# Loading the output matrix and two matrices of the first expert one stage earlier

**Profiler page.** How to read it: one execution, slowest core, us unless ns; L and a number is a source line. 1 busy time by engine, 2 the same in 40 slices (tenths; PEclk the granted TensorE clock), 3 DMA queues, 4 the chain that set the end, 5 groups by cost and what they waited for, 6 DMA issues and landing times. The chain is left out here.

```text
span 1954.4 us, 30523 instructions
## 1 busy us (share of the span) xinstructions
PE 1748.9 (89%) x10240; PEld 1254.8 (64%) x10241; DVE 1011.8 (52%) x2245; ACT 753.6 (39%) x1378; POOL 625.7 (32%) x590
## 2 busy tenths in 40 slices
PE   6999997997899999999999585999999999999960
PEld 5888876995444444444443364778787787878750
DVE  5656655234776776776760376433424324141428
ACT  3222224331346555655656333333424324141410
POOL 2511122231256666666667355000000000000015
PEclk9999998997789999999999787999999999999995
DMA  6222224674022132122000675414134134040028
GB/s 217 77 76 102 76 76 143 206 234 131 17 76 63 28 87 61 29 87 61 20 12 6 215 244 187 153 35 160 61 128 161 49 145 161 27 166 27 33 82 283
DMA packets 120144, 205.26 MB, mean 105 GB/s; under 512 B 17368, under 2 KB 50904, under 8 KB 119928
## 3 DMA queue, kind: packets, MB, share of 16 engines
q1 hardware_dynamic: 90608, 120.13, 19.4%
q0 software_dynamic: 22656, 71.99, 10.3%
q10 hardware_dynamic: 6792, 12.06, 1.7%
HBM read 135.82 MB, written 68.16 MB: 104 GB/s over the span
## 5 line engine op out<-in xcount | busy, mean ns | idle before, releaser
L1342 POOL TENSOR_TENSOR sa_pair_sum<-sa_probs 128x512 f32<-128x512 f32 (+1 forms) x320 | 367.7, 1171 | 206.8 <-ACT sa_probs L1314 205.4
L1314 ACT ACTIVATE sa_probs<-sa_psS 128x512 f32<-128x512 f32 (+1 forms) x640 | 323.3, 562 | 270.8 <-PE sa_psS L1262 136.5
L1245 PE MATMUL sa_psM<-stack_k,stack_q 96*128 96x512 f32 (+3 forms) x640 | 277.0, 448 | 18.9 <-DVE sa_piece_max L1376 7.8
L1376 DVE TENSOR_REDUCE sa_piece_max<-sa_psM 128x1 f32<-128x512 f32 x384 | 249.0, 681 | 83.3 <-PE sa_psM L1245 82.7
L1262 PE MATMUL sa_psS<-stack_q,stack_k 97*128 97x512 f32 (+1 forms) x640 | 250.4, 400 | 8.9 <-DMA stack_q<-sa_shift 6.6
L1245 PEld LDWEIGHTS sa_psM<-stack_k,stack_q 96*128 96x128 f32 x640 | 128.7, 204 | 129.8 <-DVE sa_piece_max L1376 52.6
L2099 DVE TENSOR_TENSOR ex_inner<-ex_gate,ex_psU 128x512 f32<-128x512 f32 x72 | 49.3, 686 | 249.5 <-PE ex_psU L186 249.5
L1944 POOL DMA_DIRECT2D raw_g<-L_ffn_WgT_in x7 | 5.3, 762 | 456.8 <-DVE ex_lo_g L2089 456.8
L1283 PE MATMUL sa_psO<-sa_probs,sa_v 128*32 128x512 f32 (+1 forms) x1280 | 148.4, 583 | 3.1 <-ACT sa_values L1321 2.6
L1372 DVE CUSTOM_DVE_ANT_0 sa_masked<-sa_psM,mask 128x128 bf16<-128x128 f32 (+3 forms) x256 | 121.1, 480 | 53.2 <-PE sa_psM L1245 50.1
L1262 PEld LDWEIGHTS sa_psS<-stack_q,stack_k 97*128 97x128 f32 x640 | 124.0, 195 | 38.2 <-ACT sa_probs L1314 14.8
(11 more groups left out here) (257 smaller groups left out, 3455.5 us busy)
## 6 DMA issues: line engine op xcount, KB each, us to landing
raw_g<-L_ffn_WgT_in POOLq DMA_DIRECT2D x8, 2048.0 KB
raw_u<-L_ffn_WuT_in POOLq DMA_DIRECT2D x8, 2048.0 KB
raw_d<-L_ffn_WdT_in POOLq DMA_DIRECT2D x8, 2048.0 KB
ex_x<-rows_dram SPq DMA_DIRECT2D x44, 256.0 KB, 2.6
outs_dram<-la_zeros SPq DMA_DIRECT2D x8, 1280.0 KB, 5.5
outs_dram<-ex_y ACTq DMA_DIRECT2D x36, 256.0 KB, 2.0
stack_k<-k_hi_dram SPq DMA_DIRECT2D x48, 128.0 KB
stack_q<-q_hi_dram SPq DMA_DIRECT2D x96, 64.0 KB
```

The costliest lines, as they stand in the source:

```text
L1245: ins = nc.tensor.matmul(bank[:, 0:width], q_st[own][j][0:R, tile * P:(tile + 1) * P], k_st[own][j][0:R, p * QB:p * QB + width], start=Tru ...
L1314: nc.scalar.activation(probs[i % 2][j][:, r, first:QB], psS[u % NB][:, first:QB], ACT.Exp, scale=SCALE).then_inc(probs_ready, 1)
L1342: nc.gpsimd.tensor_tensor(pair_sum[i % 2][j][:, first:QB], probs[i % 2][j][:, 0, first:QB], probs[i % 2][j][:, 1, first:QB], ALU.add).then ...
L1376: nc.vector.reduce_max(piece_max[:, j, t, p:p + 1], psM[at % TAKES % NB][:, 0:width], AX_X).then_inc(max_taken, 1)
```

**Starting point.**

| what | value |
|---|---|
| time, median of 3 runs | 1953.09 us (1952.02 to 1957.26) |
| the profiled execution: time, span | 1956.13 us, 1954.4 us |
| PE busy, share of the span | 1748.9 us, 89% |
| DVE, ACT, POOL busy | 1011.8, 753.6, 625.7 us |
| last hT store of softmax attention issued | 1090.04 us |
| first DMA of routing issued | 1094.41 us |
| first DMA of the experts' stage issued | 1216.13 us |

**Reference program.**

```python
# x: 2048 tokens x 512
x = layernorm(x + linear_attention(x))                    # 16 heads of 32, chunks of 128
xn = rmsnorm(x, w_ln1); q, k, v = xn @ Wq.T, xn @ Wk.T, xn @ Wv.T
h = softmax(causal(q k^T / sqrt(32))) @ v                 # 16 heads
x2 = x + h @ Wo.T
xn = rmsnorm(x2, w_ln2)
logits = xn @ Wr.T                                        # 8 experts, the best 2 of each token
y = sum over the 2: p_e * (silu(xn @ Wg[e].T) * (xn @ Wu[e].T)) @ Wd[e].T
out = layernorm(x + x2 + y)
```

**Change tried.** The stacks of set 0 and the tiles `raw_g`, `raw_u`, `wo`, `wo_hi`, `wo_lo` now share the same SBUF (8 x 8 KB a partition for either). In the last group of softmax attention, at the start of pairs 1 to 12, ScalarE issues one DMA each: four quarters of Wo, four of the first expert's Wg, four of its Wu. At the start of pairs 16 to 19 ScalarE and VectorE split one quarter of Wo each time. Routing no longer loads or splits Wo and loads Wd alone. To keep within the number of semaphores, the first loads of the stacks of the query blocks 1 to 3 signal one semaphore for four heads in place of one for each.

```diff
     def place_stacks(self, nc, ctx):
-        self.q_st = [self.stacks(nc, ctx, "q0"), None]
-        self.k_st = [self.stacks(nc, ctx, "k0"), None]
+        with ExitStack() as stacks:
+            self.q_st = [self.stacks(nc, stacks, "q0"), None]
+            self.k_st = [self.stacks(nc, stacks, "k0"), None]
+        self.place_after_stacks(nc, ctx)
...
-        self.first_loaded = [[self.semaphore(nc, f"first_loaded{c}{j}") for j in range(HG)] for c in range(NQ)]
+        self.first_loaded = [[self.semaphore(nc, f"first_loaded0{j}") for j in range(HG)]]
+        self.first_loaded += [[self.semaphore(nc, f"first_loaded{c}")] * HG for c in range(1, NQ)]
...
+    def load_ahead(self, eng, n, loaded):
+        if n < KT:
+            eng.dma_start(self.wo[:, n, :], self.ins["L0_ffn_WoT"][n * P:(n + 1) * P, :]).then_inc(loaded, 16)
+            return
+        m, k = (n - KT) // KT, (n - KT) % KT
+        to, of = expert_matrix(self, ("L0_ffn_WgT", "L0_ffn_WuT")[m], m, 0)
+        eng.dma_start(to[:, k], of[:, k]).then_inc(loaded, 16)
...
 # softmax_plan
+        if last and 1 <= p <= 3 * KT:
+            plan.append(("ahead", p - 1))
+        if last and 4 * KT <= p < 5 * KT:
+            plan.append(("split", p - 4 * KT))
...
 # softmax_attention, ScalarE
+                        elif item[0] == "ahead":
+                            reach(act, scores_done, n, UNITS, 0)
+                            g.load_ahead(act, item[1], wo_loaded if item[1] < KT else raw_ahead)
+                        elif item[0] == "split":
+                            act.wait_ge(wo_loaded, 16 * KT)
+                            nc.scalar.copy(g.wo_hi[:, item[1], :], g.wo[:, item[1], :]).then_inc(wo_hi_ready, 1)
...
 # softmax_attention, VectorE
+                        elif kind == "split":
+                            dve.wait_ge(wo_hi_ready, q + 1)
+                            nc.vector.tensor_tensor(g.wo_lo[:, q, :], g.wo[:, q, :], g.wo_hi[:, q, :].bitcast(F32),
+                                                    ALU.subtract).then_inc(wo_lo_ready, 1)
...
 # route, SyncE
-                for k in range(KT):
-                    sp.dma_start(wo[:, k, :], g.ins["L0_ffn_WoT"][k * P:(k + 1) * P, :]).then_inc(wo_loaded[k], 16)
                 load(0, 0)
...
 # route, ScalarE
-                for k in range(KT):
-                    act.wait_ge(wo_loaded[k], 16)
-                    nc.scalar.copy(wo_hi[:, k, :], wo[:, k, :]).then_inc(wo_hi_ready, 1)
                 split(0, 0)
...
 # route, GpSimd
-                for n, name in enumerate(("L0_ffn_WgT", "L0_ffn_WuT", "L0_ffn_WdT")):
-                    pool.dma_start(*expert_matrix(g, name, n, 0)).then_inc(g.raw_loaded[n], 16)
+                pool.dma_start(*expert_matrix(g, "L0_ffn_WdT", 2, 0)).then_inc(g.raw_loaded[2], 16)
```

More of the change, by code:

```diff
@@ L149, in place_experts, with place_after_stacks @@
     def place_experts(self, nc, ctx):
-        self.raw = [ctx.enter_context(nc.sbuf_tensor(f"raw_{n}", [P, KT, FI], F32)) for n in "gud"]
+        self.raw.append(ctx.enter_context(nc.sbuf_tensor("raw_d", [P, KT, FI], F32)))
         self.raw_loaded = [self.semaphore(nc, f"raw_loaded_{n}") for n in "gud"]
+    def place_after_stacks(self, nc, ctx):
+        self.raw = [ctx.enter_context(nc.sbuf_tensor(f"raw_{n}", [P, KT, FI], F32)) for n in "gu"]
+        self.wo = ctx.enter_context(nc.sbuf_tensor("wo", [P, KT, E], F32))
+        self.wo_hi = ctx.enter_context(nc.sbuf_tensor("wo_hi", [P, KT, E], F32R))
+        self.wo_lo = ctx.enter_context(nc.sbuf_tensor("wo_lo", [P, KT, E], F32R))
+        self.spare = ctx.enter_context(nc.sbuf_tensor("spare", [P, T], F32))
+    def load_ahead(self, eng, n, loaded):
[5 more added lines that the diff above has]
+        eng.dma_start(to[:, k], of[:, k]).then_inc(loaded, 16)
     def x1_block(self, c):
@@ L1153, in softmax_attention @@
         hT_stored = [sem(f"hT_stored{b}") for b in range(2)]
+        wo_loaded = sem("wo_loaded")
+        raw_ahead = sem("raw_ahead")
+        wo_hi_ready = sem("wo_hi_ready")
+        wo_lo_ready = sem("wo_lo_ready")
         pairs = [(q, i) for q in range(NQ) for i in range(2 * q + 2)]
@@ L1239, in group @@
                                 if own == 0 and isinstance(n, int) and n == 0:
-                                    pe.wait_ge(g.first_loaded[q % NQ][j], 16 * STACK_LOADS)
+                                    pe.wait_ge(g.first_loaded[q % NQ][j], 16 * STACK_LOADS * (HG if q % NQ else 1))
                                 else:
@@ L1327, in _ @@
                 run(act, group)
+                act.wait_ge(raw_ahead, 16 * 2 * KT)
             @block.gpsimd
@@ L1396, in _ @@
                 run(dve, group)
+                dve.wait_ge(wo_lo_ready, KT)
 def route(nc, g):
@@ L1417, in route @@
         AHEAD = 2
-        wo = sb("wo", [P, KT, E])
-        wo_hi = sb("wo_hi", [P, KT, E], F32R)
-        wo_lo = sb("wo_lo", [P, KT, E], F32R)
+        wo_hi, wo_lo = g.wo_hi, g.wo_lo
         wr = sb("wr", [P, KT, NX])
@@ L1463, in route @@
         consts = sem("consts_loaded")
-        wo_loaded = [sem(f"wo_loaded{k}") for k in range(KT)]
-        wo_hi_ready = sem("wo_hi_ready")
-        wo_lo_ready = sem("wo_lo_ready")
         set_up = sem("set_up")
@@ L1620, in step @@
                     logits(n, o)
-                pe.wait_ge(wo_lo_ready, KT)
                 run(pe, front, step)
@@ L1667, in _ @@
                 nc.vector.memset(zeros[:], 0.0).then_inc(set_up, 1)
-                for k in range(KT):
-                    dve.wait_ge(wo_hi_ready, k + 1)
-                    nc.vector.tensor_tensor(wo_lo[:, k, :], wo[:, k, :], wo_hi[:, k, :].bitcast(F32), ALU.subtract).then_inc(wo_lo_ready, 1)
                 def split(n, o):
@@ L2020, in split @@
                 def split(e, n):
-                    act.wait_ge(raw_loaded[n], 16 * (e + 1))
+                    if n == 2:
+                        act.wait_ge(raw_loaded[n], 16 * (e + 1))
+                    elif not isinstance(e, int) or e:
+                        act.wait_ge(raw_loaded[n], 16 * e)
                     for k in range(PIECES):
@@ L2307, in build @@
         g = Program(nc, ctx, ins, out)
[L2308 to L2314, removed]
+        g.place_stacks(nc, ctx)
+        with ExitStack() as projections:
+            g.place_stage(nc, projections)
+            linear_attention(nc, g)
+            softmax_inputs(nc, g)
+        softmax_attention(nc, g)
         g.clear_semaphores(nc)
```

**Outcome.** About level: a run takes 0.32% less time than it did.

The changed kernel takes 1950.29 us in the median of 14 runs (1947.56 to 1957.98), the kernel before 1957.23 us in 14 runs beside it (1952.02 to 1963.16). The ratio, taken from all runs and not from the two medians, is 0.9968, with a 95% interval of 0.9955 to 0.9980: 6.3 us less, 3.9 to 8.8 at the interval's ends.

A forecast was written before the change was run, and what follows sets the result against it. At the start of routing every engine waits for transfers. Gains of 3.8 and 4.7 us, together 8.5, less 1.8 us for issues and splits, make 6.7 us less: 1946.4 us, between 1939.5 and 1953.0 us.

The forecast's parts named there:

- The start of routing: Routing's first tile takes the first Wo quarter's place, some 3.6 us after the first issue; first product 3.8 us earlier.
- The long interval between two stores: In routing, 10.70 us between stores, read as the first expert's 6 MB in the same DMA engines; 4.7 us won.
- Twelve issues on ScalarE: Last group of softmax attention: 0.44 us each, most hidden behind the maxima's products; 1.8 us charged together with the splits.
- Four splits on ScalarE: Last group of softmax attention: 0.62 us each, hidden less than the issues; 1.8 us charged for both.
- The experts' stage: The matrices are there long before the experts' stage, so nothing more is won at its start.
- The other side: 10.70 us interval stays, issues and splits all on PE's path: 7.8 less 3.8, so 1957.1 us; slower 0.09.
- the second gain: Some 30 us after routing's start: ScalarE's stall on a tile's load goes with the matrices moved, 4.7 us.

**Why the prediction was right, and where its sizes were off.**

The main cause of the 6.3 us (3.9 to 8.8) is that 5 MB of weights no longer stand ahead of and beside the loads of routing's first tiles: 1 MB of Wo on the same queue, and 4 MB of the first expert's matrices in the same DMA engines. Two stalls go, together 9.3 us in the trace, and four splits on ScalarE give 2.0 us of it back: 7.3 us by the terms that the experiments isolated, each read from one execution. The run times alone do not apportion it: with Wo alone early the ratio is 0.9974 (0.9955 to 0.9994), with the two matrices alone 0.9979 (0.9957 to 1.0000).

- **The start of routing.** Forecast: the first tile is in use 3.6 us after the stage's first issue, the first product comes 3.8 us earlier. Measured: 3.73 us and 3.71 us. With Wo alone loaded early the first product came 5.24 us after the first issue; with the two matrices alone early, 9.06 us; before, 8.93. So this gain is Wo's. It has two parts of about equal size: the tile's load was issued 1.81 us sooner on SyncE's queue, and it was in use 1.90 us sooner after its first issue (3.73 us, 5.63 before).
- **The long interval between two stores.** Forecast: it comes from the first expert's 6 MB, and falls by 4.7 us. The cause was right: with the two matrices alone loaded early the interval was 5.10 us, with Wo alone early the stall stayed (two intervals took 15.2 us, 14.8 before, 9.6 with the change). The size was off: it fell from 10.70 to 5.10, by 5.6 us. The forecast took the following interval, 5.96 us, as what a tile needs; several tiles of that loop took 5.2 us. The wait itself shrank by 3.4 us; most of the rest lay in the awaited tile's products, which ran at a granted clock of 0.50 after PE had been busy for 1.16 of 4 us. The interval also lies otherwise than the forecast read it: it ends with the store of the awaited tile itself.
- **The same DMA engines.** Before the change, a tile's load issued on SyncE's queue at 1111.93 us was not in use until 1125.65 us, 13.7 us later, with the matrices issued on GpSimd's queue 6.6 to 8.2 us ahead of it. The DMA engines were full until 1130 us (share 1.03 to 1.09); with the change they were half idle (0.54) when the same tile's load was used. In the 4 us from 1118 us the two queues got 340 and 338 packets through, of 4 KB from GpSimd's and 0.5 KB from SyncE's. The Trainium skill, in "DMA: Bandwidth & Descriptors", section "Queues, rings and completion order", says that each DMA engine takes turns, packet by packet, between the queues that have work for it. The trace agrees: as many packets from either queue, and so an eighth of the bytes for the load with the small ones.
- **Twelve issues on ScalarE.** Forecast: 0.44 us each, most of them hidden. Measured: 0.33 to 0.36 us each, and all but hidden: with all twelve issues in place and no split, the last group's four blocks took 13.49, 28.67, 41.42 and 47.02 us, against 13.50, 28.68, 41.28 and 47.00 before (one execution of each, with one fall of the clock in either).
- **Four splits on ScalarE.** Forecast: 0.62 us each, hidden less well, 1.8 us charged for issues and splits together. Measured: 0.64 us each, of which 0.51 landed on the path, 2.05 us for the four. In the program they stand ahead of a pair's first exponentials, which release the PSUM banks that PE writes; late in the group PE has no products for the next maxima left to fill the gap (VectorE, which takes the maxima, was idle for 20 us there before the change). No run put the splits earlier in the group to test this. Moved to the start of routing, where ScalarE waits for the first tile anyway, they took that cost off the last group, and the first product of routing came 0.27 us later.
- **Not in the sum.** The forecast let the clock alone. In the profiled executions the fourth block of a group is about 1.6 us longer for each fall of the clock in it, and tiles of routing took 5.2 or about 6 us; that moves an execution by as much as the terms of the sum. The times go along with the clock: of the 35 runs of the kernel before, the fastest (1951.92 us) had a mean granted clock of 0.946 and the slowest (1965.51 us) 0.940. Over the runs the mean is 0.9435 for the kernel before and 0.9455 with the change. Part of that rise may be the change's own, as routing had 46.6 us at the lower clock before and 32.6 after in the two traces; how much of it is chance no run shows. The last group of the changed kernel's profiled execution was 5.4 us longer, of which some 3.4 are this. The fourth block of the first three groups, where none of the six kernels differs in what it computes, took 57.33 to 59.27 us from kernel to kernel, so such falls are there without the change. Whether they come more often in the last group with it is open: two executions with splits and transfers together had three falls each, at the same places, the four others none to two.
- **The experts' stage.** Forecast: nothing more is won at its start. Its first product came 6.79 us after the stage's first DMA before and after, as forecast. But the first product with Wd came after 36.0 us in the three traced kernels with the two matrices early, and after 34.4 in the three others, with one more fall of the clock some 23.5 us into the stage. If that belongs to the early loads, it takes 1.6 us of the 7.3 back; three executions against three do not show that it does.
- **The other side.** The strongest way to a slower end was that the long interval is not the matrices' doing. The run that loaded Wo alone early kept the stall (15.2 us for the two intervals) and the one that loaded the matrices alone early lost it (5.10 us for the one); both speak against it.

Forecast were 6.7 us less, and 6.3 came out. The time itself missed by more: 1946.4 us was taken off a median of three runs (1953.09 us), and beside the changed kernel's 1950.29 us the kernel before took 1957.23. The closeness of the difference is partly luck. Two misses point in opposite directions: the second gain was sized 0.9 us too small, and the net of the clock and of everything else was left at nothing, where it took about 1 us. The interval of 3.9 to 8.8 us would have held either sum.

**What to carry to other kernels.**

A bulk load that nobody needs soon can still set the pace, if a short load that is needed now stands behind or beside it: look for a wait on a small transfer some microseconds after a large one was issued on any queue, and compare the packets' sizes (0.5 KB against 4 KB here). Buffers that fall idle one stage early are the place for it, and issuing the loads from a busy engine cost next to nothing here, while a 0.64 us copy on the same engine, ahead of the work that frees PE's banks, came through at 0.51. To size a stall, subtract an undisturbed interval, not just the next one.

**What the runs showed of the hardware that was not expected.**

PE's granted clock fell in stretches in which PE was almost always busy: in the last group of the changed kernel, PE was busy for 6.48 us of the 7 us up to 1028.23 us, at the full clock, and for 6.62 us of the next 7, in which the clock fell, at a mean of 0.76. A mean of 0.76 is part of the time at 1.2 GHz and the rest at 2.4 GHz; products of the same shape (128x512) in routing took 0.63 us in one stretch and 0.39 us in another. A fall cost the last group about 1.6 us. The Trainium skill, in "TensorE: Matmul & The Clock Gate", section "What's actually happening", names these two as the clock's states; the traces agree, with 0.63 and 0.39 us beside each other in one stage. What starts a fall in so busy a stretch no run here shows; six executions had none, one, two or three of them in the last group.
